# Layer 3's mixture of experts in a four-layer gated block: third part's routing between the first part's jobs, x stored by parts, rows added sooner

### Which function is being tuned?

```python
# x: (8, 512, 256); layers 0 and 1 come before this
x = x + tanh(g_xattn[2]) * L2_xattn(layernorm(x), ctx)
x = x + tanh(g_ffn[2]) * L2_ffn(layernorm(x), ...)   # 8 experts, top 2, plus a gated shared expert
x = x + tanh(g_xattn[3]) * L3_xattn(layernorm(x), ctx)
x = x + tanh(g_ffn[3]) * L3_ffn(layernorm(x), ...)   # 16 experts, top 4

def L3_ffn(x, gate_w, w1, w3, w2):
    probs = softmax(x @ gate_w.T)                    # 16 experts
    topk_w, topk_idx = top_k(probs, 4)
    topk_w = topk_w / sum(topk_w)
    expert_out[e] = (silu(x @ w1[e]) * (x @ w3[e])) @ w2[e]
    return sum over e of scores[e] * expert_out[e]   # scores: topk_w at the chosen experts
```

### Which lines change?

In layer 3, the norm, the logits and the choice of the third part move into the loop over the jobs (iterations 2 to 15), as layer 2 has had it; the transposed tokens get two buffers of their own, `xTq`. VectorE's iterations for adding gathered rows change in layer 3 (parts 0 and 1) and layer 2 (parts 1 and 2). The one store of x at the end becomes four inside layer 3's mixture: one for each of the first two parts, two for the halves of the third, each after its rows are added; they stand on SyncE's queue behind the loads of the sorted rows.

```diff
--- before.py
+++ after.py
@@ -1871,9 +1871,6 @@
     def quads(p):
         return range(first_tile[p] // 2, first_tile[p + 1] // 2)
 
-    def xslot(n):
-        return (n if r.shared else NQ + n) % RX
-
     turned_as = {}
     for p in range(r.logits_first):
         turned_as.update({("T", q): q for q in quads(p)})
@@ -1893,6 +1890,8 @@
         if r.shared:
             xT = sb(tag + "s_xT", [P, NC, TT * P])
             Wg, Wd, wsh = sb(tag + "s_Wg", [P, NC, 4 * P]), sb(tag + "s_Wd", [P, 2, D]), sb(tag + "s_wsh", [P, TT])
+        else:
+            xTq = sb(tag + "s_xTq", [P, 2, NC, Q])
         W = sb(tag + "s_W", [P, E, (2 + FC) * D])
         rows, xTs = sb(tag + "s_rows", [P, RR, 2, D]), sb(tag + "s_xTs", [P, RX, NC, Q])
         h, hT, sg = sb(tag + "s_h", [P, 2, 2, F]), sb(tag + "s_hT", [P, RH, 2, Q]), sb(tag + "s_sg", [P, 2, Q])
@@ -1945,6 +1944,14 @@
                     if n >= RR:
                         sp.wait_ge(s.T, turned_as["S", n - RR] + 1)
                     sp.dma_start(rows[:, n % RR], pair_of(g.d_rows, n)).then_inc(s_rows[n % RR], 16)
+                if r.last:
+                    stores = [(first_tile[p], first_tile[p + 1], first_fetch[p + 1]) for p in range(NPART - 1)]
+                    half = (first_tile[NPART - 1] + TT) // 2
+                    stores += [(first_tile[NPART - 1], half, len(order) - (TT - half)), (half, TT, len(order))]
+                    for lo, hi, added in stores:
+                        sp.wait_ge(s.fetched, added)
+                        sp.dma_start(g.out[:, lo:hi], g.x[:, lo:hi]).then_inc(g.s_out, 16)
+                    sp.wait_ge(g.s_out, 16 * len(stores))
 
             @block.gpsimd
             def _(pool):
@@ -1990,7 +1997,7 @@
                     for t in range(2):
                         tile = 2 * q + t
                         for c in range(NC):
-                            turned = xT[:, c, tile * P:(tile + 1) * P] if r.shared else xTs[:, q % RX, c, t * P:(t + 1) * P]
+                            turned = xT[:, c, tile * P:(tile + 1) * P] if r.shared else xTq[:, q % 2, c, t * P:(t + 1) * P]
                             last = nc.tensor.matmul(logits_of(p)[:, tile - first_tile[p], :], turned, Wr[:, c, :],
                                                     start=c == 0, stop=c == NC - 1)
                     last.then_inc(s.logit, 1)
@@ -2043,7 +2050,7 @@
                         chosen[n, t] = pe.value_load(slots.table[0:1, p, at:at + 1], min_val=0, max_val=E - 1)
                         for c in range(NC):
                             w1 = W[:, bass.ds(chosen[n, t], 1), c * D:(c + 1) * D].rearrange("p o n -> p (o n)")
-                            last = nc.tensor.matmul(pH[:, u % 2, t], xTs[:, xslot(n), c, t * P:(t + 1) * P], w1,
+                            last = nc.tensor.matmul(pH[:, u % 2, t], xTs[:, n % RX, c, t * P:(t + 1) * P], w1,
                                                     start=c == 0, stop=c == NC - 1)
                     last.then_inc(s.H, 1)
 
@@ -2114,8 +2121,8 @@
                         if r.shared:
                             turned(turned_as["T", q], xT[:, :, q * Q:q * Q + Q])
                         else:
-                            wait(act, s.logit, q - RX + 1)
-                            turned(turned_as["T", q], xTs[:, q % RX])
+                            wait(act, s.logit, q - 1)
+                            turned(turned_as["T", q], xTq[:, q % 2])
 
                 def exps(p):
                     act.wait_ge(s.ein, p + 1)
@@ -2127,9 +2134,7 @@
                         n = jobs[i][1]
                         if n >= RX:
                             act.wait_ge(s.H, unit0[place["S", n - RX]] + 1)
-                        elif not r.shared:
-                            act.wait_ge(s.logit, NQ)
-                        turned(turned_as["S", n], xTs[:, xslot(n)])
+                        turned(turned_as["S", n], xTs[:, n % RX])
 
                 def gated(i):
                     if not 0 <= i < NJ:
@@ -2819,7 +2824,7 @@
         d = {k[len(f"L{layer}_ffn_"):]: v for k, v in g.dram.items() if k.startswith(f"L{layer}_ffn_")}
         r = Shared()
         r.tag, r.gate, r.shared_gate, r.renorm, r.final_norm, r.biases = tag, layer, False, False, None, None
-        r.shared, r.glu, r.FC, r.parts = False, False, 1, TOKEN_PARTS
+        r.shared, r.glu, r.FC, r.parts, r.last = False, False, 1, TOKEN_PARTS, layer == 3
         r.s_weights, r.loads, r.jobs = sem(tag + "_weights"), [], []
         if layer == 0:
             r.kind, r.E, r.EL, r.k = "grouped", 8, 10, 2
@@ -2851,16 +2856,16 @@
             r.logits_at, r.exps_at, r.positions_at = {1: 1, 2: 12}, {1: 2, 2: 13}, {1: 6, 2: 17}
             r.routes = [("norm", 1, -3, 0, 3), ("choose", 1, 1, 5, 1), ("assign", 1, 6, 9, 2), ("norm", 2, 9, 11, 2),
                         ("choose", 2, 12, 16, 1), ("assign", 2, 17, 20, 2)]
-            r.fetches = {0: (30, 36), 1: (46, 54), 2: (57, 62)}
+            r.fetches = {0: (30, 36), 1: (44, 53), 2: (55, 59)}
         else:
             r.kind, r.E, r.EL, r.k, r.renorm, r.glu = "sparse", 16, 16, 4, True, True
             r.router = [(e, d["gate_w"][e].rearrange("(c p) -> p c", p=P)) for e in range(r.E)]
             r.W = g.dram["m3_W"]
             r.order = lambda first: [("S", n) for n in range(first[3])]
-            r.ahead, r.logits_first = 2, 3
-            r.logits_at, r.exps_at, r.positions_at = {}, {2: -2}, {2: 2}
-            r.routes = [("choose", 2, -3, 1, 1), ("assign", 2, 2, 5, 2)]
-            r.fetches = {0: (36, 50), 1: (67, 91)}
+            r.ahead, r.logits_first = 2, 2
+            r.logits_at, r.exps_at, r.positions_at = {2: 7}, {2: 8}, {2: 12}
+            r.routes = [("norm", 2, 2, 6, 1), ("choose", 2, 7, 11, 1), ("assign", 2, 12, 15, 2)]
+            r.fetches = {0: (38, 50), 1: (65, 90)}
         if r.kind == "grouped":
             grouped_experts(nc, g, sem, r)
         elif r.kind == "expert_choice":
@@ -2909,6 +2914,7 @@
         g.d_rows, g.d_y = ([nc.dram_tensor(f"expert_{n}{p}", (rows, D), F32, kind="Internal").ap()
                             for p, rows in enumerate(ROWS_OF_PART)] for n in ("rows", "y"))
         g.d_x = nc.dram_tensor("x_kept", (P, B * NT, D), F32, kind="Internal").ap()
+        g.out, g.s_out = out.rearrange("b (t p) d -> p (b t) d", p=P), sem_kept("out_stored")
         g.s_came = [sem_kept(f"rows_came{n}") for n in range(3)]
         g.s_added = [sem_kept(f"rows_added{n}") for n in range(4)]
         prepare(nc, g, sem_kept)
@@ -2933,12 +2939,6 @@
             head_attention(nc, g, sem, "a3", "biased", laid_out("a3_"), 3)
         with stage(nc) as sem:
             moe_layer(nc, g, sem, 3)
-        s_out = sem_kept("out_stored")
-        with nc.Block() as block:
-            @block.sync
-            def _(sp):
-                sp.dma_start(out.rearrange("b (t p) d -> p (b t) d", p=P), g.x[:]).then_inc(s_out, 16)
-                sp.wait_ge(s_out, 16)
 
 
 def kernel(**inputs):
```

### What does the profiler show before the change?

One profiled execution on the slowest core, in us unless ns is written; L12 is line 12 of the kernel. 1 busy time (PEld: TensorE's weight loads), 2 busy tenths in 40 slices (PEclk: granted clock), 3 DMA queues, 4 the chain that ended last, 5 costly groups with the idle time before them and its releaser, 6 DMA issues. The chain is left out here.

```text
span 4138.2 us, 55142 instructions
## 1 busy us (share of the span) xinstructions
PE 3420.9 (83%) x18602; PEld 2189.3 (53%) x18602; DVE 2330.9 (56%) x5829; ACT 1486.8 (36%) x2152; POOL 713.2 (17%) x693
## 2 busy tenths in 40 slices
PE   6678999799999589997599588779957999956992
PEld 5432333378888354554466344368844333335882
DVE  6667888532224547776411477654356888845333
ACT  0134666522233044554111122123413666622441
POOL 0100000011213200000166100015320000026536
PEclk9887999999999798999599789879978999967996
DMA  3145822022247152220544200034526122125775
GB/s 112 47 122 174 256 65 59 26 108 103 71 158 242 44 190 57 72 72 24 173 69 87 54 16 10 6 107 145 152 75 178 49 64 58 39 91 168 241 208 169
DMA packets 250821, 430.65 MB, mean 104 GB/s; under 512 B 48454, under 2 KB 170502, under 8 KB 248358
## 3 DMA queue, kind: packets, MB, share of 16 engines
q1 hardware_dynamic: 162694, 287.79, 22.8%
q0 software_dynamic: 38912, 92.32, 8.0%
q10 hardware_dynamic: 48960, 47.20, 3.4%
HBM read 269.74 MB, written 186.78 MB: 110 GB/s over the span
## 5 line engine op out<-in xcount | busy, mean ns | idle before, releaser
L1045 DVE TENSOR_REDUCE a_nm<-a_pR 128x1 f32<-128x512 f32 (+3 forms) x1536 | 876.6, 617 | 150.7 <-PE a_pR L911 80.9
L1008 ACT ACTIVATE a_P<-a_pST 128x1024 f32<-128x1024 f32 (+3 forms) x768 | 663.1, 914 | 403.9 <-PE a_pST L934 254.5
L911 PE MATMUL a_pR<-a_ks,a_qs 96*128 96x512 bf16 (+3 forms) x1536 | 550.9, 371 | 35.4 <-DVE a_pO L1036 28.5
L934 PE MATMUL a_pST<-a_qs,a_ks 99*128 99x512 bf16 (+3 forms) x1536 | 435.4, 356 | 6.8 <-DMA a_qs<-a_dm 5.5
L911 PEld LDWEIGHTS a_pR<-a_ks,a_qs 96*128 96x128 bf16 x1536 | 144.8, 98 | 449.7 <-DVE a_nm L1045 304.0
L948 PE MATMUL a_pO<-a_P,a_V 128*17 128x512 f32 (+3 forms) x3072 | 364.6, 547 | 1.4 <-ACT a_P L1008 1.3
L934 PEld LDWEIGHTS a_pST<-a_qs,a_ks 99*128 99x128 bf16 x1536 | 149.8, 99 | 137.8 <-ACT a_P L1008 12.7
L2589 PE MATMUL m0s_pY<-m0s_W,m0s_hT 128*128 x768 | 177.4, 385 | 0.2 <-issue 0.2
L1622 POOL DMA_INDIRECT m1e_rows<-m_dxn,m_token x64 | 61.8, 966 | 633.2 <-POOLq L1468 614.0
L2046 PE MATMUL m3s_pH<-m3s_W,m3s_xTs 128*128 x704 | 169.8, 384 | 0.0
L1714 DVE TENSOR_SCALAR m1e_y<-m1e_pY,m_gain 128x256 f32<-128x256 f32 x64 | 31.0, 484 | 225.3 <-PE m1e_pY L1676 225.3
(11 more groups left out here) (537 smaller groups left out, 6417.1 us busy)
## 6 DMA issues: line engine op xcount, KB each, us to landing
a_qs<-a_dq SPq DMA_DIRECT2D x576, 64.0 KB, 2.3
m0s_rows<-expert_rows SPq DMA_DIRECT2D x48, 512.0 KB, 4.1
m3s_rows<-expert_rows SPq DMA_DIRECT2D x88, 256.0 KB, 3.5
expert_y<-m3s_ysb ACTq DMA_DIRECT2D x88, 256.0 KB, 3.6
a_dq<-a_qp SPq DMA_DIRECT2D x72, 256.0 KB, 4.4
a_dk<-a_kp SPq DMA_DIRECT2D x72, 256.0 KB, 2.4
a_ks<-a_dk SPq DMA_DIRECT2D x96, 192.0 KB, 3.1
a_ks<-a_dk SPq DMA_DIRECT2D x96, 128.0 KB, 3.0
```

Source lines behind the costliest of these rows:

```text
L911: last = nc.tensor.matmul(o[:, 0:keys], a.qs[0:KS, slot, j, t * P:(t + 1) * P], a.ks[0:KS, slot, j, 0:keys], start=True, stop=not causal)
L934: last = nc.tensor.matmul(o[:, lo:S], a.ks[0:KM, slot, 2 * pair + j, kt * P:(kt + 1) * P], a.qs[0:KM, slot, 2 * pair + j, lo:S], start=Tru ...
L1008: nc.scalar.activation(Pb[:, k % 2, 2 * pair:2 * pair + 2, lo:S], pST[:, pair, :, lo:S], ACT.Exp, scale=float(DH) ** -0.5).then_inc(s.exp, 1)
L1045: nc.vector.tensor_reduce(nm[:, step % 2, t, j:j + 1], bank(unit)[:, 0:keys], AX.X, ALU.max, negate=True).then_inc(s.used_dve, 1)
```

### What were the times without the change?

| what | before |
|---|---|
| time, median of 3 runs | 4144.91 us (4139.63 to 4146.26) |
| profiled execution, its own time | 4139.94 us |
| its span | 4138.2 us |
| share of the span busy: PE, DVE, ACT, POOL | 83%, 56%, 36%, 17% |
| layer 3's mixture, first VectorE instruction to the end | 3655.7 to 4138.2 us |
| layer 3's gathers at the end: start to start of neighbours on POOL | 1.25 us |
| layer 3's last add to x ends at | 4121.2 us |
| the store of all x, issue to landing | 13.5 us |

### What was predicted before the run?

Three places were taken to lie on the path to the end, with GpSimd's 96 gathers at 1.25 us the limit after the second part's last stored job. 10.5 + 1 + 6 + 9.5 = 27 us: 4144.9 to 4118, range 4106 to 4131.

### What happened to the run time?

Faster: a run takes 0.72% less time than it did.

The changed kernel takes 4110.64 us (median of 5, 4107.24 to 4119.98) against 4144.91 us (now also a median of 5, 4132.86 to 4146.75). The means are in the ratio 0.9928, 95% interval 0.9908 to 0.9948, so 30 us less, give or take 8. In a second set of runs it took 4115.02 us against 4144.15 us, ratio 0.9932 (0.9919 to 0.9945). All ratios here are of means, and one execution of 9885.53 us, of the kernel with layer 2's adds moved alone, is left out of that kernel's ratio.

The account below looks back on a forecast made before the run.

Parts of the forecast that it names:

- Front of layer 3, 10.5 us: Layer 3's start: first gating about 25 us sooner with routing in the loop, 10.5 us gained when the second part's jobs begin.
- second bound: Layer 3, second part: 64 scatters from 3751.2 us at about 1.27 us each, rows landing near 3840, just when wanted.
- Adds sooner in layer 3, 1 us: Layer 3's earlier adds of gathered rows: about 1 us only, as GpSimd already gathers without pause.
- Layer 2, 6 us: Layer 2's end: adds two iterations sooner free ring buffers sooner, about 6 us gained.
- The store, 9.5 us: Kernel's end: after the last add, the last half megabyte some 4 us, closing 3 us; about 9.5 us saved.
- The way to the other side: Layer 3: stores of x stretch 96 gathers from 1.25 to 1.6 us, 34 us lost, 4152 us; slower: 0.04.

### Why was the prediction right?

The forecast was 27 us less, as four terms, and the stages measure 29 us. Main cause: work or waiting was taken away at three separate places, and each lay on the path. With layer 2's adds moved alone its stage shrank by 8.1 us (317.1 to 309.0), with the third part's routing moved alone layer 3's last add came 9.5 us sooner, and with the store split alone layer 3 ended 10.4 us sooner (482.5 to 472.1). The sum is 28 us, and the whole change measures 7.8 + 21.2 = 29.0 us.

- *Front of layer 3, 10.5 us: the mechanism was right, and the exact size partly luck.* The forecast took 14 us of work in the loop off the 25 us by which VectorE could gate a job sooner: 11 us for the third part's tokens on TensorE and 3 us for table loads and VectorE's lumps. As a second bound it named the sorted rows of the second part, which begin at job 24 and come from GpSimd's scatters, whose start does not move; it put their landing near 3840 us, just when the loop would want them. VectorE's first gating came 25.4 us sooner. The work in the loop cost 8.8 us of these and not 14: 7.5 us for the tokens (the 11 us came from rows at half clock; in the loop TensorE ran at full clock) and 1.3 us for everything else. That left 16.6 us at job 22 (a job is the expert work on one pair of blocks of sorted rows, and job 23 is the first part's last), and the second bound decided. The rows landed at 3839.7 us in a stage that began 1.3 us later than before, TensorE took up job 24's rows 12.9 us sooner than before and not 16.6, and at the lower clock behind the wait it lost 2.4 us more: 10.6 us were left at job 24, 9.9 at the last add. With half of the second part's scatters left out the wait was gone and job 24 started 6.2 us sooner. So the work in the loop was put 5 us too high, and the wait with the fall of the clock, which the forecast put at next to nothing, cost 6 us; the two errors cancelled.
- *Adds sooner in layer 3, 1 us: nothing to be seen above 0.4 us.* The last add comes 9.9 us sooner with the whole change and 9.5 us sooner with the routing alone, and stretches of the changed kernel repeat to 0.6 us. In all profiles, with the adds moved or not, the 96 gathers of the second and third part take 119.9 to 121.3 us. GpSimd's gathers at 1.25 us set that stretch, and neither VectorE's cadence nor 3.8 us by which TensorE's last jobs came later mattered.
- *Layer 2, 6 us: mis-sized, it is 8.* The forecast gave no working for its 6 us, which left a tail of gathered adds behind the shared expert's last add. There is none: the shared expert's add is now the last work, and its old place lay 8.7 us under the old end.
- *The store, 9.5 us: mis-sized a little, it is 11.2* between the last add and the end (17.0 to 5.7 us). The last half megabyte landed in 2.9 us, where 4 were assumed, and the closing of the stage took some 2.8, where 3 were.
- *The way to the other side, stores that stretch the gathers from 1.25 to 1.6 us: it did not happen.* With the stores alone 96 gathers took 121.2 us, 121.0 before, though single landings grew from up to 6.0 to up to 7.1 us; the eight buffers of the gathers' ring, 10 us at that pitch, hide it.

What stays open: timed one by one against the kernel before, in one set of runs, the three parts gave 3, 5 and 10 us, 18 in all, less than their stages show and less than the whole. In that set the kernel before took 4139.1 us, in the other two 4144 to 4145, and these 5 us enter the sum of the three parts three times. The whole change without half of the scatters points the same way: in that set its stages were 36 us shorter but its time only 28 us less, in another 31 us shorter and 31 us less. That the set and not the parts is at fault is not shown: the code ahead of the changed stages varies by up to 13 us between single profiles, and with one profile of each kernel the missing 10 us cannot be put in a place.

### What carries over to other kernels?

When work is moved off the front of a pipelined loop, ask what else the loop will soon need: here 25 us became 10, with 9 us lost to the moved work itself and 6 us because the next part's rows come from scatters whose start did not move. Where the end is set by a queue of equal gathers, as here, its start and what follows it count; neither adding sooner nor TensorE's jobs ending 3.8 us later moved it. And where single executions differ by more than the effect, count each stage from an instruction of its own.

### What did the runs show of the hardware?

TensorE's clock fell with a short wait, and together they cost 6.1 us: idle 3.48 us for the second part's rows, then the first matmuls of the job behind the wait, job 23, at nearly double their length. The windows around it, in the changed kernel (granted clock third from the end):

```profile
3833.00:3835.50 2.50, 2.50 (x16) 2.23 (x15) 0.12 (x1) 1.47 (x3) 1.89 (x2) 1.00 0.55 190
3836.00:3839.70 3.70, 0.24 (x2) 0.00 (x0) 0.37 (x2) 0.58 (x1) 2.79 (x4) 1.00 0.59 193
3839.70:3844.30 4.60, 4.06 (x12) 3.17 (x13) 0.00 (x0) 0.58 (x1) 3.44 (x4) 0.63 1.01 366
3844.40:3850.00 5.60, 5.60 (x34) 4.94 (x33) 1.51 (x4) 2.55 (x6) 4.38 (x5) 1.00 0.63 198
```

The clock is 1.00 up to the wait, 0.63 on the mean of the 4.6 us behind it, and 1.00 again after that; the matmuls of job 23 took 3.63 us instead of 1.89, so it was at its lower level, 1.2 GHz, for most of them and at 2.4 GHz after. The Trainium skill, TensorE: Matmul & The Clock Gate, Part 1, says that the throttled state is the default and that activity releases it; the trace agrees, with these numbers. The fall came with this wait in each of the three executions that have it: after 3.48 and 3.91 us in the changed kernel and after 3.63 us with the routing alone, with 3.63, 3.39 and 3.56 us for the 8 matmuls behind it. Of the two executions in which half of the second part's scatters were left out, and with them the wait, one kept its clock at 1.00 from 3762 us to the end of the loop; in the other it fell twice. The first time was in TensorE's pass over the third part's tokens, to 0.63 on the mean of 5.3 us; the longest wait of that pass is 1.41 us between small matmuls, in all five executions that have it in the loop, and in the other four it kept its clock. The second time was behind a wait of 2.52 us for VectorE (its windows):

```profile
3984.00:3991.50 7.50, 4.98 (x28) 4.01 (x26) 2.03 (x5) 2.53 (x5) 5.68 (x6) 1.00 0.83 235
3991.60:3995.00 3.40, 3.40 (x11) 2.76 (x12) 2.33 (x6) 1.07 (x2) 2.61 (x3) 0.50 0.39 106
```
